# A graph-attention edge stage: its weight totals taken from bf16 one-hots and split weights

**Profiler page.** One profiled execution on the slowest core, in us unless ns is written; L12 is line 12 of the kernel. 1 busy time (PEld: TensorE's weight loads), 2 busy tenths in 40 slices (PEclk: granted clock), 3 DMA queues, 4 the chain that ended last, 5 costly groups with the idle time before them and its releaser, 6 DMA issues. The chain is left out here.

```text
span 6927.0 us, 135492 instructions
## 1 busy us (share of the span) xinstructions
PE 5485.6 (79%) x27521; PEld 4492.3 (65%) x27523; DVE 4874.5 (70%) x15126; ACT 3630.4 (52%) x10138; POOL 4101.4 (59%) x4853
## 2 busy tenths in 40 slices
PE   7577777777877776899989777777777777776499
PEld 4466666666666661799965566666666666654498
DVE  5677777777777777333356788989888988878622
ACT  4344444444444444433321788888888888864133
POOL 4677777777777775000011777777777777754122
PEclk9688888888788885899999899999999999987699
DMA  5444444444444446211135888888888888865211
GB/s 144 115 129 129 129 129 129 128 129 129 129 129 129 129 129 226 62 55 55 55 123 186 281 286 288 286 289 286 288 288 288 287 287 286 289 210 189 73 55 46
DMA packets 628643, 1211.88 MB, mean 175 GB/s; under 512 B 107668, under 2 KB 334856, under 8 KB 628582
## 3 DMA queue, kind: packets, MB, share of 16 engines
q0 software_dynamic: 244608, 752.35, 35.5%
q1 hardware_dynamic: 313460, 368.96, 17.6%
q10 hardware_dynamic: 70514, 89.90, 3.8%
HBM read 1074.36 MB, written 136.43 MB: 175 GB/s over the span
## 5 line engine op out<-in xcount | busy, mean ns | idle before, releaser
L652 POOL DMA_INDIRECT e_R<-hq_d,e_idx x1856 | 1803.4, 972 | 557.7 <-issue 547.0
L1652 POOL DMA_INDIRECT h_R<-qv_d,h_idx x1856 | 1757.0, 947 | 555.1 <-issue 521.9
L1703 PE MATMUL h_pA<-h_R,h_OH 128*128 128x256 f32 x3712 | 1030.7, 440 | 490.5 <-ACT h_OH L1752 414.5
L1703 PEld LDWEIGHTS h_pA<-h_R,h_OH 128*128 128x128 f32 x3712 | 804.3, 222 | 715.6 <-ACT h_OH L1752 390.7
L719 PE MATMUL e_pA<-e_R,e_W 128*128 128x256 f32 x3712 | 1237.9, 505 | 0.0
L719 PEld LDWEIGHTS e_pA<-e_R,e_W 128*128 128x128 f32 x3712 | 954.3, 264 | 194.5
L1688 PE MATMUL h_pK<-h_kt,h_OHT 128*128 128x256 f32 x3712 | 846.2, 380 | 20.6 <-DMA h_kt<-k_d 14.7
L1688 PEld LDWEIGHTS h_pK<-h_kt,h_OHT 128*128 128x128 f32 x3712 | 704.0, 190 | 125.3 <-DMA h_kt<-k_d 15.5
L757 ACT ACTIVATE e_ab<-e_dab 128x8 f32<-128x8 f32 x232 | 48.4, 209 | 1380.1 <-DVE e_dab L869 1380.1
L1752 ACT ACTIVATE h_OH<-h_OH,h_ssum,h_minus 128x128 f32<-128x128 f32 x1856 | 739.4, 480 | 7.8
L1780 DVE TENSOR_TENSOR h_prod<-h_pK,h_R 128x1024 f32<-128x1024 f32 x464 | 561.7, 1221 | 240.6 <-DMA h_R<-qv_d,h_idx 224.5
(11 more groups left out here) (317 smaller groups left out, 8974.7 us busy)
## 6 DMA issues: line engine op xcount, KB each, us to landing
h_kt<-k_d SPq DMA_DIRECT2D x928, 128.0 KB
e_drow<-drow_d SPq DMA_DIRECT2D x232, 256.0 KB
h_drow<-drow_d SPq DMA_DIRECT2D x232, 256.0 KB, 5.7
e_R<-hq_d,e_idx POOLq DMA_INDIRECT x1856
h_R<-qv_d,h_idx POOLq DMA_INDIRECT x1856, 5.1
x_d<-f_x SPq DMA_DIRECT2D x98, 256.0 KB, 3.0
gxrow<-x_d SPq DMA_DIRECT2D x98, 256.0 KB, 2.6
qv_d<-p_qvk ACTq DMA_DIRECT2D x98, 256.0 KB, 2.1
```

Source lines behind the costliest of these rows:

```text
L652: g.indirect_dma_start(R[:, r, n // CH, n % CH, 0:D + 1], None, s.hq_d[:, :], bass.IndirectOffsetOnAxis(ap=idx[:, h, u % IRUN, n:n + 1], a ...
L1652: g.indirect_dma_start(R[:, r, n // CH, n % CH, :], None, s.qv_d[:, :], bass.IndirectOffsetOnAxis(ap=idx[:, k, r, n:n + 1], axis=0)).then_ ...
L1703: last = pe.matmul(pA[:, n // 2, n % 2, :], OH[:, u % 2, n * CH + j, :], R[:, u % DEEP, n, j, D:], start=j == 0, stop=j == CH - 1)
```

**Old kernel.**

| what | value |
|---|---|
| median of three runs | 6932.17 us (6928.63 to 6932.3) |
| the profiled execution's own time | 6928.78 us |
| its span in the profile | 6927.0 us |
| first and last gather of the first edge stage | 234.8 and 2606.9 us |
| busy, whole span | PE 79%, PEld 65%, DVE 70%, ACT 52%, POOL 59% |
| granted TensorE clock, 300 to 2700 us | 0.81 |

**Computes.**

```python
h = x @ Wv + bv
q = h @ wq + bq
k = h @ wk + bk
e = q[src] + k[dst]
c = jnp.where(e > 0, e, NEG_SLOPE * e)
m = jax.ops.segment_max(c, dst, num_segments=n)
ex = jnp.exp(c - m[dst])
s = jax.ops.segment_sum(ex, dst, num_segments=n)
attn = ex / s[dst]
out = jax.ops.segment_sum(h[src] * attn[:, None], dst, num_segments=n)
```

**Modification.** The totals are no longer sums of `W` times the columns (1, maximum) kept in `R`. DVE multiplies the weights by the maxima and splits weight and product into three bf16 parts each (`split`: one product, then copy, subtract, copy, subtract, copy, each waiting for the one before). PE multiplies the plain bf16 one-hots with these six columns (8 bf16 matmuls in place of 8 f32 ones), and DVE adds the three parts up in one reduction. The two extra columns of `R`, the copy of the maxima into it and the copy of the totals go. The order within `maxima` shifts by one place. `totals` waits for the parts, and `sums` now waits for `W`.

```diff
-        R = sb("e_R", [P, RING, GROUP, CH, HCOLS])
+        R = sb("e_R", [P, RING, GROUP, CH, D + 1])
...
                 def totals(i, u):
                     b = RING * i + u
+                    pe.wait_ge(m_parts, b + 1)
+                    if before(i, u, RING):
+                        pe.wait_ge(m_dab, b)
                     for n in range(COLS):
-                        pe.wait_ge(m_W, COLS * b + n + 1)
-                        if n == 0 and before(i, u, RING):
-                            pe.wait_ge(m_dab, b)
-                        last = pe.matmul(pL[:, n // CH, :], W[:, u % 2, n, :], R[:, u, n // CH, n % CH, ONECOL:HCOLS],
-                                         start=n % CH == 0, stop=n % CH == CH - 1)
+                        last = pe.matmul(pL[:, n // CH, :, :], OH[:, u % 2, n, :], parts[:, n, :, :], start=n % CH == 0,
+                                         stop=n % CH == CH - 1)
                     last.then_inc(m_l, 1)
...
                     for n in (2 * half, 2 * half + 1):
+                        pe.wait_ge(m_W, COLS * b + (n + 1) * CH)
...
-                        v.tensor_copy(R[:, u, :, :, SCOL], c[:, 1, :, :])
                         v.tensor_tensor(dd[:, :], c[:, 0, :, :], c[:, 1, :, :], ALU.subtract).then_inc(m_dd, 1)
...
                     v.wait_ge(m_l, b + 1)
-                    v.tensor_scalar(rl[:, :], pL[:, :, 0], 1e-30, None, ALU.max).then_inc(m_v, 1)
-                    v.tensor_scalar(none[:, :], pL[:, :, 0], 0.5, -BIG, ALU.is_lt, ALU.mult)
+                    v.tensor_reduce(tot[:, u % 2, :, :], pL[:, :, :, :], X, ALU.add).then_inc(m_v, 1)
                     fill(0)
                     v.wait_ge(m_v, base + 1)
+                    v.tensor_scalar(rl[:, :], tot[:, u % 2, :, 0], 1e-30, None, ALU.max).then_inc(m_v, 1)
+                    v.tensor_scalar(none[:, :], tot[:, u % 2, :, 0], 0.5, -BIG, ALU.is_lt, ALU.mult)
...
-                    v.tensor_copy(ltmp[:, u % 2, :], pL[:, :, 0])
...
+                def split(i, u, part):
+                    b = RING * i + u
+                    base = LINKS_P * b
+                    if part == 0:
+                        v.wait_ge(m_w, b + 1)
+                        v.tensor_tensor(w[:, u % 2, 1, :], w[:, u % 2, 0, :], c[:, 1, :, :].rearrange("p n c -> p (n c)"),
+                                        ALU.mult).then_inc(m_split, 1)
+                        return
+                    v.wait_ge(m_split, base + part)
+                    old = w[:, u % 2, :, :] if part < 3 else rest[:, 0, :, :]
+                    k = (part - 1) // 2 if part < 5 else KPARTS - 1
+                    bf = parts[:, :, :, k].rearrange("p c w -> p w c")
+                    if part == 5:
+                        v.tensor_copy(bf, rest[:, 1, :, :]).then_inc(m_parts, 1)
+                    elif part % 2:
+                        v.tensor_copy(bf, old).then_inc(m_split, 1)
+                    else:
+                        v.tensor_tensor(rest[:, k, :, :], old, bf, ALU.subtract).then_inc(m_split, 1)
...
                         def between(n):
                             if ahead:
                                 select_columns(*ahead, (COLS - GROUP + n,))
+                            if following:
+                                split(*following, n)
                         merge(*past, base, tiles, between)
                     else:
                         select_columns(*ahead, range(COLS - GROUP, COLS))
+                        for part in range(GROUP):
+                            split(*following, part)
+                    if following:
+                        for part in range(GROUP, LINKS_P + 1):
+                            split(*following, part)
```

More of the change, by code:

```diff
@@ L59 @@
 CAPACITY = float(-(-N * 5 // (4 * EXPERTS)))
-QCOL, ONECOL, SCOL, HCOLS = D, D + 1, D + 2, D + 3
+QCOL = D
 ACOLS = D + 1
@@ L603, in edges0 @@
         dd = sb("e_dd", [P, COLS])
-        w = sb("e_w", [P, 2, COLS])
+        w = sb("e_w", [P, 2, 2, COLS])
+        rest = sb("e_rest", [P, 2, 2, COLS])
+        parts = sb("e_parts", [P, COLS, 2, KPARTS], BF16)
         rl = sb("e_rl", [P, GROUP])
-        ltmp = sb("e_ltmp", [P, 2, GROUP])
+        tot = sb("e_tot", [P, 2, GROUP, 2])
         none = sb("e_none", [P, GROUP])
@@ L615, in edges0 @@
         pA = ctx.enter_context(nc.psum_tensor("e_pA", [P, 2, GROUP // 2, 2, D], F32))
-        pL = ctx.enter_context(nc.psum_tensor("e_pL", [P, GROUP, 2], F32))
+        pL = ctx.enter_context(nc.psum_tensor("e_pL", [P, GROUP, 2, KPARTS], F32))
         pS = ctx.enter_context(nc.psum_tensor("e_pS", [P, 512], F32))
@@ L625, in edges0 @@
         m_row = [s.sem(f"e_row{u}") for u in (0, 1)]
-        (m_v, m_one, m_oh, m_oht, m_q, m_mx, m_mxe, m_dd, m_w, m_W, m_l, m_sum, m_dab, m_ab, m_tmp, m_done, m_old, m_z) = (
-            s.sem("e_" + n) for n in ("v", "one", "oh", "oht", "q", "mx", "mxe", "dd", "w", "W", "l", "sum", "dab",
+        (m_v, m_oh, m_oht, m_q, m_mx, m_mxe, m_dd, m_w, m_W, m_l, m_sum, m_dab, m_ab, m_tmp, m_done, m_old, m_z) = (
+            s.sem("e_" + n) for n in ("v", "oh", "oht", "q", "mx", "mxe", "dd", "w", "W", "l", "sum", "dab",
                                       "ab", "tmp", "done", "old", "z"))
-        LINKS_S, LINKS_M, LINKS_C = 3, 7, GROUP
+        m_split, m_parts = s.sem("e_split"), s.sem("e_parts")
+        LINKS_S, LINKS_M, LINKS_C, LINKS_P = 3, 8, GROUP, 5
         LINKS = LINKS_S + LINKS_M + LINKS_C
@@ L651, in gather @@
                     for n in range(COLS):
-                        g.indirect_dma_start(R[:, r, n // CH, n % CH, 0:D + 1], None, s.hq_d[:, :],
+                        g.indirect_dma_start(R[:, r, n // CH, n % CH, :], None, s.hq_d[:, :],
                                              bass.IndirectOffsetOnAxis(ap=idx[:, h, u % IRUN, n:n + 1], axis=0)
                                              ).then_inc(m_g[r], 16)
-                g.wait_ge(m_one, 1)
                 fetch_indices(0, 0)
@@ L743, in weights @@
                         act.wait_ge(m_sum, 2 * (b - 1))
-                    act.activation(w[:, u % 2, :], dd[:, :], ACT.Exp).then_inc(m_w, 1)
+                    act.activation(w[:, u % 2, 0, :], dd[:, :], ACT.Exp).then_inc(m_w, 1)
                     act.wait_ge(m_w, b + 1)
@@ L747, in weights @@
                     for n in range(COLS):
-                        act.activation(W[:, u % 2, n, :], OH[:, u % 2, n, :], ACT.Copy, scale=w[:, u % 2, n:n + 1]
+                        act.activation(W[:, u % 2, n, :], OH[:, u % 2, n, :], ACT.Copy, scale=w[:, u % 2, 0, n:n + 1]
                                        ).then_inc(m_W, 1)
@@ L780, in _ @@
                 v.memset(run[:, 0:1], -BIG)
-                v.memset(R[:, :, :, :, ONECOL], 1.0).then_inc(m_one, 1)
                 def copy_destinations(i, u):
@@ L845, in maxima @@
                     v.wait_ge(m_l, b + 1)
-                    v.tensor_scalar(rl[:, :], pL[:, :, 0], 1e-30, None, ALU.max).then_inc(m_v, 1)
-                    v.tensor_scalar(none[:, :], pL[:, :, 0], 0.5, -BIG, ALU.is_lt, ALU.mult)
+                    v.tensor_reduce(tot[:, u % 2, :, :], pL[:, :, :, :], X, ALU.add).then_inc(m_v, 1)
                     fill(0)
                     v.wait_ge(m_v, base + 1)
-                    v.reciprocal(rl[:, :], rl[:, :]).then_inc(m_v, 1)
+                    v.tensor_scalar(rl[:, :], tot[:, u % 2, :, 0], 1e-30, None, ALU.max).then_inc(m_v, 1)
+                    v.tensor_scalar(none[:, :], tot[:, u % 2, :, 0], 0.5, -BIG, ALU.is_lt, ALU.mult)
                     fill(1)
                     v.wait_ge(m_v, base + 2)
-                    v.tensor_tensor(sn[:, :], pL[:, :, 1], rl[:, :], ALU.mult).then_inc(m_v, 1)
+                    v.reciprocal(rl[:, :], rl[:, :]).then_inc(m_v, 1)
                     fill(2)
                     v.wait_ge(m_v, base + 3)
-                    v.tensor_tensor(sn[:, :], sn[:, :], none[:, :], ALU.add).then_inc(m_v, 1)
+                    v.tensor_tensor(sn[:, :], tot[:, u % 2, :, 1], rl[:, :], ALU.mult).then_inc(m_v, 1)
                     fill(3)
                     v.wait_ge(m_v, base + 4)
+                    v.tensor_tensor(sn[:, :], sn[:, :], none[:, :], ALU.add).then_inc(m_v, 1)
+                    v.wait_ge(m_v, base + 5)
                     v.tensor_tensor_scan(run[:, 1:GROUP + 1], s.fresh[:, ds(b * GROUP, GROUP)], sn[:, :],
                                          run[:, 0:1], ALU.add, ALU.max).then_inc(m_v, 1)
-                    v.tensor_copy(ltmp[:, u % 2, :], pL[:, :, 0])
-                    v.wait_ge(m_v, base + 5)
+                    fill(4)
+                    v.wait_ge(m_v, base + 6)
                     v.tensor_tensor(old[:, :], run[:, 0:GROUP], s.fresh[:, ds(b * GROUP, GROUP)], ALU.add
                                     ).then_inc(m_v, 1)
-                    fill(4)
-                    v.wait_ge(m_v, base + 6)
+                    v.wait_ge(m_v, base + 7)
```

(4 more changed lines are left out.)

**Predicted.** The prediction took POOL's queue of gathers in the first edge stage as the bound. Half of the 50 us lost where gathers meet columns, plus a few, made 32 us off 6932: 6900 us, range 6872 to 6950.

**Effect.** Change in run time: -0.55%.

The changed kernel took 6891.71 us (median of five runs, 6890.13 to 6892.57) against 6930.56 us before (five runs, 6925.21 to 6932.3): a ratio of 0.9945, 95% interval 0.993 to 0.9959, or 39 us less. The profiled execution took 6890.13 us with a span of 6888.2 us.

What follows compares the result with a forecast made beforehand.

Steps and rivals of the forecast that it cites:

- The queue of gathers bounds the stage.: First edge stage: POOL issues gathers without other idling, about 10.2 us per turn of eight, and this bounds the time.
- What PE saves lies off the path.: First edge stage: PE's 16 passes fewer per turn only lengthen its wait for gathers; by itself 1 or 2 us gained.
- DVE's additions, about 0.9 us a turn, fit narrowly into its 1.2 us of waiting.: DVE, each turn: five operations at 152 ns, 0.76 us, plus short waits, narrowly fit its wait for gathered values.
- The last gather of each turn meets a one-hot column at its end, 0.22 us a turn, about 50 us.: Turn's end: last gather takes 1.17 us against 0.95, read as it and a DVE column hindering each other, over 232 turns.
- The small operations move the columns apart by 0.1 us each, so the meeting shifts or goes.: DVE's turn: interleaved small operations shift the one-hot columns some 0.1 us each, so their clash with the last gather probably shifts or goes.
- half of the 50 us, and a few more: Whole kernel: DVE, with hardly any slack, gives back part of the 50 us, leaving 32 us off 6932.

Runs made afterwards that it cites:

- run 1: The kernel before with all eight one-hot columns made ahead of the merge, none between the merge steps: 6910.25 us against 6922.43.
- run 7: The kernel before with the one-hot columns compared against an f32 row of indices in PSUM, not a bf16 one in SBUF: 6923.0 us against 6930.92.
- run 8: The kernel before with the merge steps' second operand a constant row in PSUM, the sums left out of the output: 6896.46 us against 6932.17.

**Why the prediction came out right, and where its reason did not.**

The kernel went from 6930.56 to 6891.71 us; 6900 us was forecast, with a range of 6872 to 6950. The main cause: in the first edge stage the time is the sum of 1856 gathers that POOL issues without a pause. A gather is held up when it starts 0.1 to 0.3 us into one of DVE's merge steps, most of all in the first half of that stretch (1.17 to 1.20 us at 0.10 and 0.15, 1.00 at 0.30, where the median is 0.946). Between 300 and 2568 us 184 gathers started 0.1 to 0.25 us into a step before the change and 4 after it. The gathers summed to 1803.4 us before and 1767.7 us after, 35.7 of the 39 us. That the merge step is what holds them was shown: with the step's second operand moved to PSUM, which leaves the sums out of the output but keeps the order and the waits (a step took 0.48 us in place of 0.49), the old kernel took 6896.46 us against 6932.17, and the 213 gathers that started 0.15 us into a step took 0.949 us in the mean (1.169 us before).

*The queue of gathers bounds the stage.* Right. In ten profiles the time from the first to the last gather was the gathers' sum plus 558 us of gaps plus 11 to 17 us.

*What PE saves lies off the path.* Right. PE's totals fell from 428.6 to 79.8 us busy, and PE then waited 463.5 us for the maxima. Halving the totals in the old kernel, with a tile of ones for the weights, took 14 us off (6908.74 us against 6922.43), but the profile puts 10.5 of them in the gathers' own lengths again (1792.9 us against 1803.4), not in a wait that ended earlier.

*DVE's additions, about 0.9 us a turn, fit narrowly into its 1.2 us of waiting.* They fit, but the term was mis-sized and one was missing. DVE's busy time over the kernel rose by 54.5 us (4874.5 to 4929.0), 0.23 us a turn: each of the seven new operations shows 169 to 211 ns, 1.30 us a turn together where the two that went had 0.34, so they overlap their neighbours, and the 152 ns that were charged for each were too much. What nearly used up the slack was a pause that I had not seen coming: about 3.2 us before the first scan in every fourth turn, 173.7 us in all, with 275 more packets of instructions fetched. The loop had grown from 296 to 340 instructions, by my count. The old loop got the same pause (160.4 us, 55 times) and the same 275 packets from 68 memsets ahead of it. So the pause comes once in each pass of the loop, and with it five packets. What decides whether a loop has it was not shown: with 120 and with 94 memsets ahead of the changed loop it stayed (174.0 and 205.6 us).

*The last gather of each turn meets a one-hot column at its end, 0.22 us a turn, about 50 us.* This is the step that failed, although its size was right (49.5 us beyond the median length, 44.6 of them in merge steps). I read the end of the gather and took the operation that ended with it. The cause stood at its start: a merge step already under way. With no columns between the merge steps the old kernel had as many gathers over 1.0 us (245, against 216) and took 6910.25 us against 6922.43; with the columns reading PSUM it had 266 and took 6923.0 us against 6930.92.

What the traces show of the hold: a gather that starts 0.15 us into a merge step of 0.49 us, with both tensors in SBUF, took 1.169 us, one that starts with the step 0.950, one that starts 0.05 us after it 0.947, and with the second operand in PSUM one that starts 0.15 us in took 0.949. By what means the step holds the gather, they do not show.

*The small operations move the columns apart by 0.1 us each, so the meeting shifts or goes.* It went, but not so: the merge steps follow each other every 0.64 us instead of every 0.63. What changed is the phase of the whole chain, that is, where in DVE's turn the gathers start. Before, DVE waited for the gathers in each of 225 turns, and so met the eighth gather at nearly the same offset each time: of 186 gathers over 1.1 us 183 are the eighth of their turn. After, DVE waited for them 61 times and ran at its own pace. In that pace four gathers instead of 184 start 0.1 to 0.25 us into a merge step.

Why this pace falls so well was not settled. It isn't firm: with 94 memsets in front of the same loop the changed kernel took 6905.1 us, where without them it took 6894.61 beside it (one execution took 6931.99), and with 120 it kept 19 us of the gain (6903.45 us against 6922.43 of the kernel before). The sum took half of the 50 us, and a few more, as the gain (32 us); the time beyond the median length fell from 49.5 to 13.6 us, 36 us. With the wrong partner in the meeting, and a pace that nobody had worked out, it is in good part luck that the forecast came within 8 us.

**What to carry to other kernels.**

Where POOL issues gathers without a pause, look at their spread of lengths before anything else: if some take longer, see which DVE operation is under way when they start, and what it reads from SBUF. Moving one of the merge step's two tensors to PSUM took the hold away at every offset here (0.947 to 0.974 us a gather, 36 us in all, in a run that left the sums out of the output). A shift of DVE by chance is a gain that the next small edit can take back (6905.1 us against 6894.61 with 94 memsets ahead of the loop). And when a change makes an engine's loop longer, count its instructions: the pause at the loop's head here (173.7 us between 300 and 2600 us) stood in no engine's busy time, only as idle time of DVE before the first scan, put down to `issue`, and in the packets of the instruction queue (315 against 40).

**What the runs showed of the hardware that was not expected.**

- A gather's length depends on the offset of its start in DVE's merge step: 0.947 us at 0.05 us, 1.17 to 1.20 at 0.10 to 0.15, 0.96 at 0.35 (the kernel before), 1.12 at 0.20, 1.07 at 0.25 (run 1), 1.00 at 0.30 (run 7). With one of the step's two tensors in PSUM (run 8) it is 0.947 to 0.974 us at every offset.
- A loop of 296 instructions on DVE (by my count) ran without a pause, and paused 2.9 us in each pass (160.4 us in 55) when 68 instructions were put ahead of it.
- Operations that run once before a loop of 2.3 ms moved the kernel's time by over 10 us in the median: 68 memsets took 11 us off the kernel before (6911.5 against 6922.43), 94 put 10.5 on the changed one (6905.1 against 6894.61). In the second case 63 gathers instead of 2 start 0.1 to 0.25 us into a merge step.
